# Scatters of a mixture-of-experts kernel: which earlier scatters each one waits for

### What is the reference?

```python
logits = t @ gate_w.T
probs = softmax(logits)
topv, topi = top_k(probs, 6);  topv = topv / sum(topv)
cw = zeros((T, E)).at[arange(T)[:, None], topi].add(topv)
g = einsum('td,eid->eti', t, eg_w)
u = einsum('td,eid->eti', t, eu_w)
routed = einsum('eti,edi,te->td', silu(g) * u, ed_w, cw)
shared = silu(t @ sg_w.T) * (t @ su_w.T) @ sd_w.T
out = x + routed + shared
```

### Which lines change?

One semaphore for each of the two buffers replaces the common one. A scatter waits for its own buffer's previous scatter, and for the other buffer's scatters only up to the first unit of its own expert, by a count read from a new table `landed_of`; a unit past the last expert's end has its own number in the table, so that it waits for all. The table is made in the shared-expert stage beside the two tables that exist. The two memsets that TensorE waits for stand ahead of the eight first gathers instead of behind them. Cut to its core:

```diff
 (place_blocks)
+step(nc.vector.scalar_tensor_tensor(out=reached[:], in0=ends[:, 0, :], scalar=token[:, 0:1], in1=ends[:, 0, :],
+                                    op0=ALU.is_lt, op1=ALU.mult))
+step(nc.vector.scalar_tensor_tensor(out=reached[:, E - 1:E], in0=ends[:, 0, E - 1:E], scalar=token[:, 0:1], in1=token[:, 0:1],
+                                    op0=ALU.is_lt, op1=ALU.mult))
+nc.vector.tensor_reduce(unit[:, 2:3], reached[:], AX.X, ALU.max).then_inc(dve_unit, 1)
 (shared_expert, TensorE)
-for a in range(2):
+for a in range(3):
     last = nc.tensor.matmul(ps_unit[:, a, :], unit[:, a:a + 1], ident[:], start=True, stop=True)
 (unit_tables)
+for q in range(2):
+    last = nc.vector.tensor_scalar(landed_of[:, q:UNITS:2], ps_unit[:, 2, q:UNITS:2], float(2 + q), None, ALU.add)
+step(last)
+nc.vector.tensor_scalar(landed_of[:], landed_of[:], 1, 4, ALU.arith_shift_right, ALU.arith_shift_left)
 (routed_experts, GpSimd; k = m + 6, turn = (m - 3) // 2)
                              compute_op=ALU.add).then_inc(added[q], 16)
+def others(u):
+    return pool.value_load(landed_of[0:1, bass.ds(u, 1)], min_val=16, max_val=16 * ((UNITS + 3) // 2))
-def step(m, pair, k, gathers=True):
+def step(m, pair, k, turn, gathers=True):
+    landed = others(m - 3)
...
     pool.wait_ge(dve_y, ONE + m - 2)
-    pool.wait_ge(added, FIRST + 16 * (m - 3))
+    pool.wait_ge(added[1 - k % 2], FIRST + 16 * turn)
+    pool.wait_ge(added[k % 2], landed)
...
+nc.gpsimd.memset(carry[:], 0.0).then_inc(pool_0, 1)
+nc.gpsimd.memset(prod[:, I:NI * P], 0.0).then_inc(pool_0, 1)
 for q in range(2):
     nc.gpsimd.indirect_dma_start(xg[q][:, 1, :], ...
 for k in range(4, 4 + ROUND):
     gather(k, token_of[:, k:k + 1])
-nc.gpsimd.memset(carry[:], 0.0).then_inc(pool_0, 1)
-nc.gpsimd.memset(prod[:, I:NI * P], 0.0).then_inc(pool_0, 1)
 (routed_experts, VectorE; before = n // 2)
-def weigh(n, q):
-    dve.wait_ge(added, FIRST + 16 * (n - 1))
+def weigh(n, q, before):
+    dve.wait_ge(added[q], FIRST + 16 * before)
```

More of the change, by code:

```diff
@@ L1168, in _, with shared_expert @@
                     normed(b + 1, range(2, ST))
-def shared_expert(nc, sem, following, ps, ident, HS, hT, logits, token_of, weight_of, expert_of, base_of, ends_of,
+def shared_expert(nc, sem, following, ps, ident, HS, hT, logits, token_of, weight_of, expert_of, base_of, landed_of, ends_of,
                   slab, warm, ring, split_w, out, stored, first_rows, rows, ld_first, ld_ring, added, begin, spill):
@@ L1218, in shared_expert @@
         step_of = sb("step_of", [P, E - 1])
-        unit = sb("unit", [P, 2])
+        unit = sb("unit", [P, 3])
+        reached = sb("reached", [P, E])
         over = sb("over", [P, E - 1])
@@ L1227, in shared_expert @@
         ps_table = ps_c
-        ps_unit = ps_r[0:1, 0:2 * P].rearrange("p (a n) -> p a n", a=2)
+        ps_unit = ps_r[0:1, 0:3 * P].rearrange("p (a n) -> p a n", a=3)
         def place_of(k):
@@ L1308, in _ @@
                     nc.gpsimd.tensor_scalar(in_lane[b][:], count[:], lane[:, t, r:r + 1], None, ALU.is_equal).then_inc(pool_lane, 1)
-            for k in range(begin.shape[-1]):
-                nc.gpsimd.dma_start(begin[:, k:k + 1], ident[:, 0:1]).then_inc(added, 16)
+            for q in range(2):
+                nc.gpsimd.dma_start(begin[:, q:q + 1], ident[:, 0:1]).then_inc(added[q], 16)
             pool.wait_ge(dve_tt, 1)
@@ L1513, in place_blocks @@
                 step(nc.vector.tensor_tensor(over[:], over[:], step_of[:], ALU.mult))
-                nc.vector.tensor_reduce(unit[:, 1:2], over[:], AX.X, ALU.add).then_inc(dve_unit, 1)
+                nc.vector.tensor_reduce(unit[:, 1:2], over[:], AX.X, ALU.add)
+                step(nc.vector.scalar_tensor_tensor(out=reached[:], in0=ends[:, 0, :], scalar=token[:, 0:1], in1=ends[:, 0, :],
[3 more added lines that the diff above has]
+                nc.vector.tensor_reduce(unit[:, 2:3], reached[:], AX.X, ALU.max).then_inc(dve_unit, 1)
                 step(nc.vector.tensor_tensor(blocks[:, 0:1, :], ends, blocks[:, 0:1, :], ALU.subtract))
@@ L1634, in add_down, with routed_experts @@
     nc.vector.tensor_tensor(hs, ps_d[i % 2][:], hs, ALU.add).then_inc(dve_acc, 1)
-def routed_experts(nc, sem, counters, ps, ident, token_of, weight_of, expert_of, base_of, ends_of, rows, ring, xg, ld_first, ld_x, ld_ring,
+def routed_experts(nc, sem, counters, ps, ident, token_of, weight_of, expert_of, base_of, landed_of, ends_of, rows, ring, xg, ld_first, ld_x, ld_ring,
                    added, begin, stored, split_w, out, last_out, last_rows):
@@ L1658, in routed_experts @@
     ACT_ROUNDS = (UNITS - 2 - 4) // ROUND
-    FIRST = 16 * begin.shape[-1]
+    FIRST = 16
     STORED = 16 * (NB - 1 + ST)
@@ L1707, in scatter @@
                                              bounds_check=T + P - 1, oob_is_err=True,
-                                             compute_op=ALU.add).then_inc(added, 16)
+                                             compute_op=ALU.add).then_inc(added[q], 16)
             def take_waits(done):
@@ L1732, in _ @@
                 gather(k, token_of[:, k:k + 1])
-            nc.gpsimd.memset(carry[:], 0.0).then_inc(pool_0, 1)
-            nc.gpsimd.memset(prod[:, I:NI * P], 0.0).then_inc(pool_0, 1)
             pool.wait_ge(pool_0, 2)
-            pool.wait_ge(added, FIRST)
+            pool.wait_ge(added[0], FIRST)
             pool.wait_ge(stored, STORED)
@@ L1741, in _ @@
                 for j in range(ROUND):
-                    step(ROUND * g + (4 + j), HELD * g + (4 + ROUND + j) // 2, 4 + ROUND + j)
+                    step(ROUND * g + (4 + j), HELD * g + (4 + ROUND + j) // 2, 4 + ROUND + j, HELD * g + (1 + j) // 2)
             for m in range(4 + ROUND * POOL_ROUNDS, UNITS + 3):
-                step(m, (m + ROUND) // 2, m + ROUND, gathers=m + ROUND < UNITS)
-            pool.wait_ge(added, FIRST + 16 * UNITS)
+                step(m, (m + ROUND) // 2, m + ROUND, (m - 3) // 2, gathers=m + ROUND < UNITS)
+            for q in range(2):
+                pool.wait_ge(added[q], FIRST + 16 * ((UNITS + 1 - q) // 2))
         @block.tensor
@@ L1909, in low_products, with step @@
                                         hT[0][:].bitcast(F32), ALU.subtract).then_inc(dve_h, 1)
-            def step(n, q, pair, b, k, gathers=True, more=True):
+            def step(n, q, pair, b, k, before, gathers=True, more=True):
                 product(n)
@@ L1916, in step @@
                     nc.vector.tensor_copy(gidx[k % ROUND][:], token_of[:, bass.ds(n + 2 + ROUND, 1)]).then_inc(dve_i, 1)
-                weigh(n - 1, 1 - q)
+                weigh(n - 1, 1 - q, before)
                 low_products(n)
@@ L1920, in step @@
                     low_rows(n + 2, q, x_turned[:])
-            dve.wait_ge(added, FIRST)
+            dve.wait_ge(added[0], FIRST)
             for q in range(2):
@@ L1927, in _ @@
                 if n:
-                    weigh(n - 1, 1 - n)
+                    weigh(n - 1, 1 - n, 0)
                 low_rows(n + 2, n, from_bank(n))
@@ L1932, in _ @@
                 for j in range(ROUND):
-                    step(ROUND * g + (2 + j), j % 2, HELD * g + (4 + j) // 2, (4 + j) // 2 % HELD, 4 + ROUND + j)
+                    step(ROUND * g + (2 + j), j % 2, HELD * g + (4 + j) // 2, (4 + j) // 2 % HELD, 4 + ROUND + j,
+                         HELD * g + (1 + j) // 2)
             for n in range(2 + ROUND * DVE_ROUNDS, UNITS):
-                step(n, n % 2, (n + 2) // 2, (n + 2) // 2 % HELD, n + 2 + ROUND, gathers=n + 2 + ROUND < UNITS, more=n + 2 < UNITS)
-            weigh(UNITS - 1, (UNITS - 1) % 2)
+                step(n, n % 2, (n + 2) // 2, (n + 2) // 2 % HELD, n + 2 + ROUND, (n - 1) // 2,
+                     gathers=n + 2 + ROUND < UNITS, more=n + 2 < UNITS)
+            weigh(UNITS - 1, (UNITS - 1) % 2, (UNITS - 1) // 2)
 def program(nc, x, ctxT, wqkT, bqk, ln1, ln2, wqk, wv, wo, gateT, whole, out):
@@ L1947, in program @@
         ident = sb("ident", [P, P])
+        causal_at = nc.sbuf_base
         causal = sb("causal", [P, P])
@@ L1957, in program @@
         base_of = sb("base_of", [1, UNITS], I32)
+        landed_of = nc.alloc_sbuf_tensor_at("landed_of", [1, UNITS], I32, offset=causal_at)
         ends_of = sb("ends_of", [1, E], I32)
         xg = [sb(f"xg{q}", [P, 2, D]) for q in range(2)]
-        begin = sb("begin", [P, 3])
+        begin = sb("begin", [P, 2])
         ld_first = [sem(f"ld_first{q}") for q in range(2)]
-        ld_xg, ld_ring, added, stored = [sem(f"ld_xg{q}") for q in range(2)], sem("ld_ring"), sem("added"), sem("stored")
+        ld_xg, ld_ring, added, stored = [sem(f"ld_xg{q}") for q in range(2)], sem("ld_ring"), [sem(f"added{q}") for q in range(2)], sem("stored")
         reserved = sb("slab", [P, EW + 3 * GU], F32R)
@@ L1996, in program @@
             of_routed = routed_counters(sem)
-            shared_expert(nc, sem, of_routed, ps, ident, HS, hT, logits, token_of, weight_of, expert_of, base_of, ends_of,
```

(3 more changed lines are left out.)

### What does the profiler show before the change?

One profiled execution on the slowest core, in us unless ns is written; L12 is line 12 of the kernel. 1 busy time (PEld: TensorE's weight loads), 2 busy tenths in 40 slices (PEclk: granted clock), 3 DMA queues, 4 the chain that ended last, 5 costly groups with the idle time before them and its releaser, 6 DMA issues. The chain is left out here.

```text
span 2161.3 us, 39406 instructions
## 1 busy us (share of the span) xinstructions
PE 2079.7 (96%) x11422; PEld 1803.0 (83%) x11423; DVE 1200.2 (56%) x2621; ACT 1083.6 (50%) x2760; POOL 969.6 (45%) x992
## 2 busy tenths in 40 slices
PE   7899999999999999999998999989999999999996
PEld 6788888988888898888986777779888988898996
DVE  6756566464655646466467577635444445444553
ACT  6634344343443434344345213247767777777773
POOL 2545454544544455354531414335444445444542
PEclk9999999999999999999999999999999999999998
DMA  3214343443434334343433411086776777677543
GB/s 111 94 69 163 125 141 117 159 160 107 158 118 153 124 134 166 119 138 123 143 131 146 156 68 49 23 292 164 204 198 162 181 206 185 164 188 201 106 78 39
DMA packets 140694, 300.66 MB, mean 139 GB/s; under 512 B 16800, under 2 KB 16800, under 8 KB 138592
## 3 DMA queue, kind: packets, MB, share of 16 engines
q1 hardware_dynamic: 115392, 241.26, 31.8%
q0 software_dynamic: 24960, 58.21, 14.3%
q10 hardware_dynamic: 288, 0.53, 0.1%
HBM read 177.51 MB, written 122.42 MB: 139 GB/s over the span
## 5 line engine op out<-in xcount | busy, mean ns | idle before, releaser
L1831 ACT COPY xm<-xp 32x256 f32<-32x256 f32 x864 | 348.4, 403 | 21.0
L774 POOL TENSOR_TENSOR chunk_hi<-chunk_raw,zero 128x512 fp32r<-128x512 f32 x153 | 159.4, 1042 | 244.3 <-DMA chunk_raw<-in_whole 244.3
L1706 POOL DMA_INDIRECT out<-y,sidx x111 | 178.3, 1606 | 112.6 <-DVE y L1899 48.1
L1005 DVE TENSOR_TENSOR pT_lo<-ps,pT_hi 128x384 fp32r<-128x384 f32 (+2 forms) x256 | 111.2, 455 | 177.0 <-ACT pT_hi L937 172.7
L1713 POOL TENSOR_TENSOR carry<-ident 128x1 f32<-128x1 f32 x202 | 90.9, 450 | 259.1 <-DMA out<-y,sidx 243.3
L776 POOL TENSOR_TENSOR chunk_raw<-chunk_raw,chunk_hi 128x512 fp32r<-128x512 f32 x153 | 197.6, 1292 | 12.0
L923 ACT ACTIVATE prob<-ps,negmax 128x512 f32<-128x512 f32 (+3 forms) x256 | 131.7, 527 | 110.1 <-DVE negmax L967 110.1
L978 DVE SCALAR_TENSOR_TENSOR HS<-ps,rinv,HS 128x512 f32<-128x512 f32 x260 | 176.7, 739 | 2.6 <-PE ps L68 2.6
L1904 DVE TENSOR_TENSOR prod<-ps,silu 128x352 f32<-128x352 f32 x111 | 58.1, 524 | 212.6 <-PE ps L68 209.4
L66 PE MATMUL ps<-ring,xT_0hi 128*128 x448 | 150.1, 335 | 1.2 <-DVE xT_0lo L1882 1.2
L66 PE MATMUL ps<-ring,xT_1hi 128*128 x440 | 147.9, 336 | 0.0
(11 more groups left out here) (342 smaller groups left out, 6139.0 us busy)
## 6 DMA issues: line engine op xcount, KB each, us to landing
ring<-split_weights SPq DMA_DIRECT2D x240, 272.0 KB
chunk_raw<-in_whole SPq DMA_DIRECT2D x153, 256.0 KB, 2.7
split_weights<-chunk_hi SPq DMA_DIRECT2D x153, 256.0 KB, 2.4
split_weights<-chunk_raw SPq DMA_DIRECT2D x153, 256.0 KB, 2.6
xg<-in_wqk SPq DMA_DIRECT2D x16, 512.0 KB, 3.7
x_spill<-x SPq DMA_DIRECT2D x4, 1024.0 KB, 4.0
xg<-in_wv SPq DMA_DIRECT2D x8, 512.0 KB, 3.4
xg<-in_wo SPq DMA_DIRECT2D x8, 512.0 KB, 5.0
```

The source lines that it names most:

```text
L774: nc.gpsimd.tensor_tensor(chunk_hi[k][:], chunk_raw[k][:], zero[:].to_broadcast([P, CH]), ALU.add).then_inc(chunk_high, 1)
L1005: nc.vector.tensor_tensor(pT[1][:, 0:split, w], ps_t[k % 2][:, 0:split * P].rearrange("p (j t) -> p j t", t=P), pT[0][:, 0:split, w].bitca ...
L1706: nc.gpsimd.indirect_dma_start(out, bass.IndirectOffsetOnAxis(ap=sidx[q][:], axis=0), y[q][:], None, bounds_check=T + P - 1, oob_is_err=Tr ...
L1831: nc.scalar.copy(xm[b][rows_to, :, g, :], block_of).then_inc(act_m, 1)
```

### How long did it take before?

| | before |
|---|---|
| median of 3 runs | 2161.27 us (2157.8 to 2164.25) |
| the profiled execution, time | 2163.06 us |
| the profiled execution, span | 2161.3 us |
| TensorE (PE) busy, share of the span | 2079.7 us, 96% |
| VectorE (DVE) busy | 1200.2 us, 56% |
| ScalarE (ACT) busy | 1083.6 us, 50% |
| GpSimd (POOL) busy | 969.6 us, 45% |
| scatter issue, L1706 | x111, 178.3 us, 1606 ns each; idle before 112.6 us |
| wait-taking addition on GpSimd, L1713 | x202, 90.9 us; idle before 259.1 us, of that 243.3 us until a scatter landed |
| DMA in chain that ended last | 8% of the span, by scatters (`out<-y,sidx`) |

### What was predicted before the run?

The prediction took TensorE to set the pace in the routed experts at 6.23 us per unit, with stalls from the scatter chain. Sum: 2161.3 − 24 (stalls) − 4 (start) + 0.5 (table), about 2134 us, range 2128 to 2149.

### What happened to the run time?

New time over old: 0.9863, so faster.

| | before | after |
|---|---|---|
| median | 2160.18 us (2157.8 to 2164.25, 4 runs) | 2131.61 us (2127.03 to 2133.4, 4 runs) |
| ratio | | 0.9863, 95% interval 0.984 to 0.9885: 25 to 35 us less |
| span of the profiled execution | 2161.3 us | 2131.0 us |

What follows compares the result with a forecast made beforehand.

Steps and rivals of the forecast that it cites:

- The main cause: Routed experts: each scatter waits for the previous landing; loop 5.8 us undisturbed, over 9 us disturbed by weights, TensorE 6.23 us.
- About 27 us of stalls, of which 24 would come back: Routed experts, third unit's transposes to last but one's: 693.7 us against 666 without stalls; about 24 of 27 us return.
- Inside an expert a scatter may take some 12.4 us instead of 6.2 to land before anything waits for it: Scatters inside an expert: each waits only for its own buffer's last, so a landing has 12.4 us instead of 6.2.
- only an expert's first unit waits for everything, and one such wait fits the next unit's slack: Change of expert: only its first unit, and empty units at the end, wait for everything; the next unit's slack absorbs one.
- Memsets ahead of the gathers, 4 us: Start of the stage: TensorE's 3.39 us pause goes and slow matmuls behind it may shrink, 4 us in all.
- The new table of counts and its register loads, 0.5 us on the path: Table: small VectorE operations, one matmul and a register load per scatter cost about 0.5 us on the path.
- Slower, if landings double under load: Two scatters in flight share DMA engines; landings pass 15 us, stalls double, about 2185 us; slower had chance 0.03.
- only the start's gain, if overlap merely doubles landings: Scatters: overlap doubles landing times at equal throughput, so only the start's gain stays, about 2157 us; no separate chance given.
- The last scatter still waits for its predecessor: End of the kernel: the final scatter's wait for the one before remains; no size given.

### Why was the prediction right, but for the size of the start?

The prediction was 2134 us, in a range of 2128 to 2149; measured were 2131.61 us. Two differences cancelled in part: the start gained twice what was expected, and the stage was entered 1.5 us later, which no run ties to the change.

*The main cause: the serial chain of scatters lost time only while expert weights streamed in, and letting two scatters of one expert be in flight took that loss away.* It holds. From TensorE's transposes for the third unit of 128 tokens to those for the last but one the stage took 693.7 us before and 669.5 us after. With everything as changed except that each scatter again waited for all earlier ones, the kernel took 2156.8 us, 0.08% above the kernel before (interval −0.07 to +0.22%) instead of 1.37% below it. With the streams of weights cut to one partition in 128 and every wait of the old kernel kept, it took 2133.5 us beside 2154.3 us for the kernel before, and the stage 666.2 us, which is TensorE's 6.23 us for each of 107 units. With the overlapping scatters alone, the memsets left where they had been, the kernel took 2136.8 us, 20 us less than with full waits; the added code by itself accounts for some 5 us of such a difference (below).

*About 27 us of stalls, of which 24 would come back.* 24.2 us came back between the two profiles, and 3.3 us are left above the 666 us. That it agrees this closely is in part luck: beside the kernel before at 2154.3 us, the scatters alone gained 18 us (13.6 to 22.4) and the memsets alone 5.6 us (2.6 to 8.6), which together is less than the 28.6 us (25 to 35) of the whole change beside 2160.2 us, though within the intervals.

*Inside an expert a scatter may take some 12.4 us instead of 6.2 to land before anything waits for it; only an expert's first unit waits for everything, and one such wait fits the next unit's slack.* It holds. From issue to landing a scatter took 4.9 us in the median before and 5.0 after, at most 8.4 before and 9.6 after, which is under 12.4; GpSimd's waiting addition was held by one 18 times instead of 95, and behind a delayed first scatter of an expert the next followed in 3.4 to 4.0 us. The Trainium skill says in "DMA: Bandwidth & Descriptors", section "Anatomy of one DMA", that the fixed cost of a DMA is mostly the confirmation that its last byte has landed. That two in flight hardly lengthened each other fits this; no run here takes a landing apart. The same page of the Trainium skill, in "Rules for kernel authors", says that an accumulating DMA reads its destination and writes it later, so that another write to the same bytes in between is lost; that is the reason for the remaining wait at a change of expert, and no run here shows such a loss.

*Memsets ahead of the gathers, 4 us.* Two memsets for which TensorE waits were issued ahead of eight gathers instead of behind them, and 4 us were expected from it. This is the term that was mis-sized. From TensorE's first transposes in the stage to the third unit's it took 28.9 us before and 20.9 after, 8.0 us less. With the memsets moved and nothing else changed it was 21.6, 7.3 us less. The prediction counted the pause of 3.39 us and almost nothing for what stood behind it. In the timeline before (start us, duration us, engine, line, operation; idle before in brackets), behind that pause:

```profile
1425.84 0.90 PE L1785 MATMUL ps<-ident,prod 128*128 128x128 f32 x3 [1.32 <-issue]
1426.39 0.64 PE L66 MATMUL ps<-ring,xT_1hi 128*128 x1
1426.83 0.49 PE L67 MATMUL ps<-ring,xT_1hi 128*128 x1
1427.12 0.49 PE L68 MATMUL ps<-ring,xT_1lo 128*128 x1
```

The pause was followed by another 1.32 us of waiting, of which 0.25 us were left with the memsets alone, and then by matmuls at the lower of TensorE's two clock levels, 0.49 us each where they take 0.32 at the higher (1.2 and 2.4 GHz): some 18 of them, starting 0.29 instead of 0.16 us apart, 2.4 us. The clock granted over this stretch was 0.82 before and 1.00 after. The Trainium skill's "TensorE: Matmul & The Clock Gate", section "What's actually happening", says that the clock is set by how busy the engine has been; the trace agrees in that the slow matmuls followed the pause.

The number of slow matmuls is not fixed, however. With overlapping scatters and the memsets behind the gathers, a pause of 3.17 us and the same 1.32 us were followed by 8 of them instead of 18. And in five of the six profiles 9 to 12 matmuls of the first unit ran at the lower level as well, behind two waits of 1.1 and 1.2 us; only in the profile of the changed kernel, behind the same two waits, none did. That is worth some 1.3 us of its 8.0, and the change of order does not account for it, as with the memsets alone the first unit's slow matmuls were there.

With the memsets alone the kernel gained 5.6 us (2.6 to 8.6). In the kernel that had the memsets ahead but again waited for all earlier scatters, nothing of it could be measured: the chain of scatters set the pace there, and from a landing to the next start it took 0.99 us instead of 0.92, some 5 us over the first 97 scatters. Beside overlapping scatters the memsets were worth 7.1 us in one profile each (stage entry to the end, 723.8 us with them behind the gathers and 716.7 ahead).

*The new table of counts and its register loads, 0.5 us on the path.* Not settled. The stage was entered 1.5 us later after the change, but among the five other profiles, two with the table, the entry lay between 1409.9 and 1413.1 us, and the earliest was one with the table. What making the table costs is below this spread. The 0.07 us that the new code adds to a link of the chain counts only where the chain sets the pace, which it no longer does over most of the stage after the change.

*Slower, if landings double under load; or only the start's gain, if overlap merely doubles landings.* Neither happened: the median went from 4.9 to 5.0 us, and the longest landing grew by 1.2 us.

*The last scatter still waits for its predecessor.* It does: the chain after ends with a landing of 4.71 us and the scatter that it released.

### What carries over to other kernels?

A serial chain of DMAs is to be judged by its link under load and not by its median: here 5.8 us against 6.23 us per unit looked free, while one or two links of each expert's six or seven took 7 to 9.4 us as long as weights were streamed, and the cost showed as small stalls of TensorE, two engines further on. Before ordering everything by one semaphore, ask which pairs can really collide; a small table of counts, read by the issuing engine, keeps the needed waits and drops the rest. What is added between a landing and the next issue is paid at every link while the chain sets the pace: here 0.07 us, some 5 us in all.

### What did the runs show of the hardware that was not expected?

An accumulating scatter of 128 rows of 2 KB took 4.4 to 5 us from issue to landing when alone and up to 8.7 us in one-at-a-time order while weights streamed. In the changed kernel the longest, 9.6 us, was an expert's last, and the next scatter was issued only after it, 10.6 us behind its start. Where a second one was issued 3.4 to 4 us behind a first, the first landed in 6.6 to 7.6 us and the second in 4.8 to 5.9 us (the trace's landing records).

A pause of 3.39 us on TensorE, with four small transposes and a further 1.32 us of waiting behind it, was followed by some 5 us of matmuls at half the clock; with the pause gone and 0.25 or 0.83 us of waiting left in its place, the matmuls there stayed at the full clock. Two waits of 1.1 and 1.2 us, with eight transposes between them, were followed by 9 to 12 matmuls at half the clock in five profiles and by none in the sixth.
